# Sorting three batches' tokens by expert before the expert products of an attention and mixture-of-experts kernel

### Which function is being tuned?

```
x = x + layernorm(attention_causal(layernorm(x)))
src = layernorm(x)
f = ln1(src + attention_full(src))
gates = softmax(f @ gW + gb)                   # 8 experts
top2_scores, top2_idx = top_k(gates, 2)        # two experts a token
h = relu(f @ W1[e] + b1[e])                    # 128 -> 256, for each expert
y = h @ W2[e] + b2[e]                          # 256 -> 128
out = sum over e of w[e] * y[e]                # w is 0 outside the top two
x = x + layernorm(ln2(f + out))
```

### What does the change do?

For batches 0 to 2 each token's two experts get a place in a list that is sorted by expert and padded to tiles of 128, at most 24 tiles a batch. A new piece `rank` works out the places with products against constant matrices. GpSimd scatters each token's features to both of its places in DRAM (16 indirect DMAs a batch), and loads each tile's weights by an indirect DMA from a copy of all weights in DRAM (24 a batch). Pieces X (transposing two tiles), G (first product of a tile) and Z (second product) count half a piece, so two go to a step. SyncE stores the tiles' results, and GpSimd gathers them back (16 indirect DMAs a batch), weighs and adds them to `XF`, which replaces `acc`. A step with one half-size piece gets one product with zeros. Batch 3 keeps the dense experts, which are no longer scheduled behind those of batch 2. GpSimd's split of the maxima comes first in its step, and its indirect DMAs come last. Some buffers shrink: the rings of queries and keys from 6 to 5, that of `ys` from 6 to 3, `xTm` from two to one, and the projections' full-precision buffers to half their width.

```diff
-QRING, VRING, PRING, YRING = 6, 3, 3, 6
+QRING, VRING, PRING, YRING = 5, 3, 3, 3
...
+TILES = (2 * N // P + E - 1 + 1) // 2 * 2
+PAIRS = TILES // 2
+HALF = 0.5
+WROW = FF + 2 * D + 2
+WRING = 6
...
-            end = self.experts(b, end)
+            end = self.experts(b, 0) if b == APART_BATCH else self.sorted_experts(b, end)
...
+    def sorted_experts(self, b, t):
+        at = self.put(("moe", b, "rank"), self.step[("moe", b, "top")] + 3, False)
+        apart = 1 if batch_end(1, b) + 3 < LAST - 3 * LEAD else 2
+        for k in range(2 * NT):
+            self.put(("moe", b, "scatter", k), at + 3 + k // apart, False)
+        load = at + 3 + 2 * NT // apart
+        pieces = [("X", 0), ("X", 1)]
+        for i in range(TILES + 1):
+            if i < TILES:
+                pieces.append(("G", i))
+            if i:
+                pieces.append(("Z", i - 1))
+            if i % 2 and i // 2 + 2 < PAIRS:
+                pieces.append(("X", i // 2 + 2))
+        t = max(t, load)
+        for piece in pieces:
+            stage, n = piece
+            if stage == "X":
+                begin = load if n < 2 else max(load, self.step[("moe", b, "X", n - 2)] + 1)
+                self.put(("moe", b, "xload", n), begin, False)
+                t = max(t, begin + 3)
+            elif stage == "G":
+                begin = load - WRING + n if n < WRING else max(load, self.step[("moe", b, "Z", n - WRING)] + 1)
+                if b and n < WRING:
+                    begin = max(begin, self.step[("moe", b - 1, "Z", TILES - WRING + n)] + 1)
+                self.put(("moe", b, "wload", n), begin, False)
+                t = max(t, begin + 3, self.step[("moe", b, "X", n // 2)] + 1)
+            else:
+                t = max(t, self.step[("moe", b, "G", n)] + 1)
+            t = self.put(("moe", b, *piece), t, HALF)
+            if stage == "Z":
+                self.put(("moe", b, "zstore", n), t + 1, False)
+        for c in range(NC):
+            self.put(("moe", b, "b", c), t - 1, False)
+        begin = t + 3
+        for k in range(2 * NT + 2):
+            self.put(("moe", b, "gather", k), begin + k, False)
+        for c in range(NC):
+            done = begin + NT * (c + 1) + 2
+            self.put(("moe", b, "ln5", c), done, False)
+            self.put(("moe", b, "ln6", c), done + 5, False)
+            self.put(("moe", b, "put", c), done + 8, False)
...
+def fills(t):
+
+
+    if not 2 <= t < LAST - LEAD or sum(MAKING.get(piece[2], 0) > 0.4 for piece in side(t)) > 1:
+        return 0
     u, s = AT[t - 1]
-    return STEPS[u][s][1] != 0
+    making = max([0] + [MAKING.get(piece[2], 0) for piece in side(t)])
+    return 0 if STEPS[u][s][1] == 0 or making >= 0.6 else 1 if making > 0.5 else 2
...
+                elif stage == "rank":
+                    pe.wait_ge(sel_ready, b + 1)
+                    bank = new_narrow(piece)
+                    chosen = sel[:, :, :].rearrange("p t e -> p (t e)")
+                    n = NT * E
+                    nc.tensor.matmul(bank[:, 0:n], strict[:, :], chosen, start=True, stop=False, skip_group_check=True)
+                    for t in range(1, NT):
+                        nc.tensor.matmul(bank[:, t * E:n], every[:, :], chosen[:, 0:n - t * E], start=False,
+                                         stop=t == NT - 1, skip_group_check=True)
+                    for t in range(NT):
+                        nc.tensor.matmul(bank[:, n:n + E], every[:, :], chosen[:, t * E:(t + 1) * E], start=t == 0,
+                                         stop=t == NT - 1, skip_group_check=True)
+                    nc.tensor.matmul(bank[:, n + E:n + E + 1], strict[:, :], every[:, 0:1], start=True, stop=True,
+                                     skip_group_check=True).then_inc(vector_ready, 1)
...
+                elif stage == "X":
+                    g = PAIRS * b + piece[3]
+                    pe.wait_ge(xg_loaded[g % 2], 16 * (g // 2 + 1))
+                    bank = new_narrow(piece)
+                    for i in range(2):
+                        ins = nc.tensor.transpose(bank[:, i * P:(i + 1) * P], xg[g % 2][:, i, :], ident[:, :])
+                    ins.then_inc(scalar_ready, 1)
+                elif stage == "G":
+                    i = piece[3]
+                    g = TILES * b + i
+                    wait(pe, scalar_taken, scalar_no[("moe", b, "X", i // 2)] + 1)
+                    pe.wait_ge(wg_loaded[g % WRING], 16 * (g // WRING + 1))
+                    bank = new_narrow(piece)
+                    x = xgT[(PAIRS * b + i // 2) % 2]
+                    for f in range(2):
+                        ins = nc.tensor.matmul(bank[:, f * P:(f + 1) * P], wg[g % WRING][:, f * P:(f + 1) * P],
+                                               x[:, (i % 2) * P:(i % 2 + 1) * P], start=True, stop=True)
+                    ins.then_inc(scalar_ready, 1)
+                elif stage == "Z":
+                    i = piece[3]
+                    g = TILES * b + i
+                    wait(pe, scalar_taken, scalar_no[("moe", b, "G", i)] + 1)
+                    bank = new_narrow(piece)
+                    for f in range(2):
+                        ins = nc.tensor.matmul(bank[:, 0:D], hg[g % 2][:, f * P:(f + 1) * P],
+                                               wg[g % WRING][:, FF + f * D:FF + (f + 1) * D], start=f == 0, stop=f == 1)
+                    ins.then_inc(scalar_ready, 1)
...
+                elif stage == "rank":
+                    n, k = NT * E, b % 2
+                    if b:
+                        wait(dve, scattered, 16 * 2 * NT * b)
+                    if b > 1:
+                        wait(dve, combined, NC * (b - 1))
+                    share, count, before, begin = (tiles_e[:, i, :] for i in range(4))
+                    along = lambda x, m: x.rearrange("p (a e) -> p a e", a=1).to_broadcast([P, m, E])
+                    bank = ready(piece)
+                    V.tensor_copy(lane[:, :], bank[:, n + E:n + E + 1])
+                    ch.link(V.tensor_scalar(share, bank[:, n:n + E], 1.0 / P, 0.0, ALU.mult, ALU.add))
+                    square = compared[:, 0:E, :]
+                    ch.link(V.tensor_tensor(square, share.rearrange("p (e a) -> p e a", a=1).to_broadcast([P, E, E]),
+                                            along(number[:, 0:E], E), ALU.is_gt))
+                    ch.link(V.reduce_sum(count, square, AX.X))
+                    ch.link(V.tensor_tensor(square, before_e[:, :, :], along(count, E), ALU.mult))
+                    ch.link(V.reduce_sum(before, square, AX.X))
+                    ch.link(V.tensor_scalar(begin, before, float(P), 0.0, ALU.mult, ALU.add))
+                    V.tensor_tensor(place.rearrange("p (t e) -> p t e", e=E),
+                                    bank[:, 0:n].rearrange("p (t e) -> p t e", e=E), along(begin, NT), ALU.add
+                                    ).then_inc(vector_taken, 1)
+                    taken(piece)
+                    for of, to in ((place.rearrange("p (t e) -> p t e", e=E), where_f), (ge, gate[k])):
+                        for j in range(2):
+                            ins = V.tensor_tensor(picked[:, j, :, :], first_second[:, j, :, :], of[:, :, :], ALU.mult)
+                        ch.link(ins)
+                        ch.link(V.reduce_sum(to[:, :, :].rearrange("p j t -> p (j t)"),
+                                             picked.rearrange("p j t e -> p (j t) e"), AX.X))
+                    V.tensor_copy(where[k][:, :], where_f[:, :, :].rearrange("p j t -> p (j t)"))
+                    ch.link(V.tensor_tensor(compared[:, :, :], along(before, TILES),
+                                            number[:, :].rearrange("p (i a) -> p i a", a=1).to_broadcast([P, TILES, E]),
+                                            ALU.is_le))
+                    ch.link(V.reduce_sum(tile_e, compared[:, :, :], AX.X))
+                    ch.link(V.tensor_scalar(tile_e, tile_e, float(P), -float(P), ALU.mult, ALU.add))
+                    ch.link(V.tensor_tensor(tile_e, tile_e, lane[:, :].to_broadcast([P, TILES]), ALU.add))
+                    V.tensor_copy(wrow[k][:, :], tile_e).then_inc(places_ready, 1)
...
+                elif stage == "X":
+                    g = PAIRS * b + piece[3]
+                    if g > 1:
+                        wait(act, scalar_ready, scalar_no[("moe", (g - 2) // PAIRS, "G", 2 * ((g - 2) % PAIRS) + 1)] + 1)
+                    A.copy(xgT[g % 2][:, :], ready(piece)[:, 0:2 * P]).then_inc(scalar_taken, 1)
+                elif stage == "G":
+                    g = TILES * b + piece[3]
+                    if g > 1:
+                        wait(act, scalar_ready, scalar_no[("moe", (g - 2) // TILES, "Z", (g - 2) % TILES)] + 1)
+                    bank = ready(piece)
+                    for f in range(2):
+                        of, at = slice(f * P, (f + 1) * P), FF + 2 * D + f
```

(127 more changed lines are left out.)

101 lines of the change are left out of this document (64 added, 37 removed).

### What did one profiled run look like?

One profiled execution on the slowest core, in us unless ns is written; L12 is line 12 of the kernel. 1 busy time (PEld: TensorE's weight loads), 2 busy tenths in 40 slices (PEclk: granted clock), 3 DMA queues, 4 the chain that ended last, 5 costly groups with the idle time before them and its releaser, 6 DMA issues.

```text
span 1474.2 us, 29230 instructions
## 1 busy us (share of the span) xinstructions
PE 1370.1 (93%) x10419; PEld 506.0 (34%) x10496; DVE 1193.1 (81%) x2884; ACT 1082.9 (73%) x1789; POOL 388.9 (26%) x812
## 2 busy tenths in 40 slices
PE   4899999999999999998999988999999998999996
PEld 2332233333222222322333333333333332334564
DVE  6978888789899999999987767889999998952153
ACT  1267766776678888687799755788998987888764
POOL 4410005202410000240441250133514115212334
PEclk7679999999999999999999988999999999999998
DMA  5420010201020000021010100010020110100000
GB/s 153 115 58 20 21 45 17 61 20 33 17 60 17 10 23 17 22 60 30 17 55 20 33 20 9 17 23 22 16 58 17 34 37 20 32 4 5 18 8 15
DMA packets 51826, 47.18 MB, mean 32 GB/s; under 512 B 19936, under 2 KB 36128, under 8 KB 51680
## 3 DMA queue, kind: packets, MB, share of 16 engines
q1 hardware_dynamic: 48560, 44.04, 11.3%
q10 hardware_dynamic: 3120, 1.26, 0.3%
HBM read 24.96 MB, written 20.19 MB: 31 GB/s over the span
## 4 chain that ended last, share of the span: by engine, by line
PE 74%; DVE 14%; issue 5%; ACT 4%; POOL 3%; DMA 0%; SPq 0%; ACTq 0%; POOLq 0%; DVEq 0%
PE PS L714 23%; PE PS L670 13%; PE PS L825 8%; PE PS L836 8%; DVE mx L900 7%; PE PS L687 7%; PE PS L723 4%; PE PS L696 4%; PE PS L749 2%; ACT PR L1179 2%; PE PS L643 1%; DVE bnst L913 1%; DVE masked L897 1%; ACT PR L1183 1%; PE PS L756 1%
## 5 line engine op out<-in xcount | busy, mean ns | idle before, releaser
L900 DVE TENSOR_REDUCE mx<-PS 128x1 f32<-128x512 f32 x1280 | 804.4, 682 | 85.4 <-PE PS L670 74.8
L1179 ACT ACTIVATE PR<-PS 128x1024 f32<-128x1024 f32 (+3 forms) x541 | 494.4, 919 | 177.5 <-PE PS L696 95.6
L714 PE MATMUL PS<-PR,vsb 128*32 128x512 f32 (+3 forms) x3584 | 446.6, 571 | 0.0
L1183 ACT ACTIVATE PR<-PS 128x512 f32<-128x512 f32 (+3 forms) x710 | 359.8, 570 | 86.8 <-PE PS L687 55.0
L687 PE MATMUL PS<-Q,K 27*128 27x512 f16 (+3 forms) x1792 | 390.3, 369 | 31.8 <-DVE mx L900 14.8
L670 PE MATMUL PS<-K,Q 24*128 24x512 f16 (+3 forms) x1792 | 343.0, 375 | 17.9 <-DMA K<-k_st 6.4
L897 DVE CUSTOM_DVE_ANT_0 masked<-PS,causal 128x384 bf16<-128x384 f32 (+3 forms) x512 | 226.7, 486 | 47.1 <-PE PS L670 44.3
L670 PEld LDWEIGHTS PS<-K,Q 24*128 24x128 f16 x1792 | 87.5, 91 | 516.0 <-issue 164.1
L1389 POOL TENSOR_TENSOR acc<-acc,ys 128x256 f32<-128x256 f32 x128 | 93.7, 738 | 259.2 <-ACT ys L1272 243.5
L687 PEld LDWEIGHTS PS<-Q,K 27*128 27x128 f16 x1792 | 103.7, 91 | 125.2 <-DVE mx L900 49.6
L836 PE MATMUL PS<-w,hT 128*128 128x128 f32 x1024 | 144.6, 285 | 0.8 <-DVE mx L900 0.4
(11 more groups left out here) (154 smaller groups left out, 930.8 us busy)
## 6 DMA issues: line engine op xcount, KB each, us to landing
Q<-q_st SPq DMA_DIRECT2D x140, 48.0 KB
K<-k_st SPq DMA_DIRECT2D x140, 48.0 KB
q_st<-part SPq DMA_DIRECT2D x21, 256.0 KB, 3.0
k_st<-part SPq DMA_DIRECT2D x21, 256.0 KB, 3.6
o_st<-OS SPq DMA_DIRECT2D x256, 18.0 KB
oT<-o_st SPq DMA_DIRECT2D x7, 512.0 KB, 4.5
X<-in_L_attn_x_dram SPq DMA_DIRECT2D x4, 512.0 KB, 8.5
out_dram<-acc SPq DMA_DIRECT2D x8, 256.0 KB, 2.3
```

Of the source, the lines that this page charges most:

```text
L714: ins = nc.tensor.matmul(PS[32 * h:32 * h + 32, AC, o:CH], vsb[j % VRING][:, kt, 9 * head:9 * head + 32], PR[t % PRING][:, h, o:CH], start ...
L900: V.tensor_reduce(top, bank[:, 0:width], AX.X, ALU.max, negate=True).then_inc(vector_taken, 1)
L1179: A.activation(to[:, 2 * g:2 * g + 2, o:CH], PS[:, lo:hi + 1, o:CH], ACT.Exp).then_inc(scalar_taken, 2)
L1183: A.activation(to[:, 2 * g + hp, o:CH], PS[:, k, o:CH], ACT.Exp).then_inc(scalar_taken, 1)
```

### What were the times without the change?

| what | us |
| --- | --- |
| median of 3 runs | 1475.44 |
| lowest and highest | 1468.41, 1476.87 |
| the profiled execution, its own time | 1476.43 |
| its span in the profile | 1474.2 |
| TensorE products busy | 1370.1 (93%) |
| VectorE busy | 1193.1 (81%) |
| ScalarE busy | 1082.9 (73%) |
| GpSimd busy | 388.9 (26%) |

### Faster or slower?

The kernel now needs 4.8% more time.

The changed kernel took 1543.13 us in the median of four runs (1542.25 to 1545.09), against 1471.93 us for the kernel before (four runs, three of them those of the table above): a ratio of 1.0485, with a 95% interval of 1.0441 to 1.0528. It is slower by 71 us. The page of its profiled execution, in three lines: the span, the busy time of the engines, and the shares of the chain that ended last.

The account below looks back on a forecast made before the run. TensorE was taken to set the pace where experts run, with VectorE's floor close behind. Freed steps -48, earlier batch 3 -15, rank and selection +12, GpSimd +8 sum to -43 us: 1432 us, range 1390 to 1470.

Parts of the forecast that it names:

- Freed steps give back 0.6 us each, 48 us in all: Attention steps of batches 0 to 2: some 80 lose their expert piece and get fillers, 0.6 us each, -48 us.
- The products that make room for this: Sorted experts on TensorE: 27 us of products plus 7 for transposes and ranks, 34 instead of 72 us a batch.
- Rank and selection cost VectorE 12 us: Rank and selection work added on VectorE: about +12 us.
- GpSimd costs 8 us, in the tail: Indirect DMAs and weighted gathers meet batch 3's additions in the tail, with three ring buffers instead of six: +8 us.
- Batch 3's first half starts earlier: the tail shrinks by 15 us: Behind the last attention step: batch 3's first half of dense experts starts earlier, fitting around its front, -15 us.
- The way to end slower: Indirect DMAs hold GpSimd 500 us in all, delaying splits, half-products and sums; TensorE waits. Slower by over 1%: chance 0.13.

### Why the prediction failed

The forecast was faster by 43 us, to 1432; the kernel became slower by 71 us, to 1543.13. The main cause is GpSimd's in-order queue. The change gives it 168 indirect DMAs of about 1 us and 48 weighted additions, and bunches them: where the gathers of one batch met the scatters of the next, a step's worth took it 3.54 us while a step usually takes 2.61 us. It fell behind, its split of the maxima began 21 us after they were ready (TensorE idle 17.87 us in one piece), and its sums came late too (VectorE held for 35.2 us in three waits). With the same instructions and bytes, only the gathers of two batches spread over twice as many steps, batch 0's moved behind batch 1's scatters, and the closing norms moved with them, the kernel took 1506.84 us: 36 of the 71 us. Point by point:

- *Freed steps give back 0.6 us each, 48 us in all.* Right in kind, somewhat high: 235 loaded steps became 148, a loaded step with full attention usually takes 3.00 us and a free one 2.52, and with each step at the usual (median) length of its kind the sum fell by 38 us. A freed step falls to about VectorE's floor and no lower, as forecast: its four row maxima take VectorE 2.49 us (798.4 us for 1280). The products that make room for this were put too low: the sorted experts take TensorE 39 us a batch, transposes and ranks included, where 34 were computed.
- *Rank and selection cost VectorE 12 us.* Near: the rank holds it for 4.6 to 4.9 us a batch without a break (701.47 to 706.10 us for batch 0), 14 us for three, and the selection adds 1.5 us. What the time lost by it was not measured apart.
- *GpSimd costs 8 us, in the tail.* This step failed. GpSimd was costed only where its work meets batch 3's additions in the tail, with no sum behind the 8 us, and in the attention steps it was given nothing. In fact it set the pace at attention steps 316 to 320 of 448 (30 us over the usual lengths) and at 386 and 387 (14 us), and in part of the extra 21 us at steps 224 to 255: with SyncE issuing the scatters and weight loads, those steps lost 11 us less. Its busy share, 34% of the span, hides this, since the work comes in bursts of 30 to 90 us.
- *Batch 3's first half starts earlier: the tail shrinks by 15 us.* It did start earlier, and the tail still grew from 89.8 to 103.1 us. Moving the closing norms of batch 2 eight steps later gained only 3 us. With 14 of batch 2's 16 gathers left out, on top of the other repairs, the tail fell from 101.7 to 85.6 us. So GpSimd's rate held it: 2.2 us for a gather with its weighing and adding, between sums of 0.75 us.
- *Not in the sum:* SyncE's copy of the weights and clearing of the lists, issued just ahead of the load of a unit's queries and keys, cost 10 us at attention step 38. Issued two steps later, the kernel took 1531.08 us, 12 us less.
- *The way to end slower* (each indirect DMA holds GpSimd for about 3 us, so that splits and batch 3's sums come late: 1510 us) named the right queue and, with the late split, one of the right waits. The other, VectorE held by the sums of batches 0 and 1, it didn't name, and its price was wrong: an indirect DMA takes 0.97 to 1.01 us on the engine, with 0.30 us to the next, 1.3 us. Even at that price the bursts sufficed.

The added DMA traffic, 88.72 MB for 47.18, isn't the cause: with the gathers spread, and with the scatters and weight loads issued by SyncE as plain DMAs, the same bytes moved and the kernel was 36 and 33 us faster. An indirect DMA is over on GpSimd before its data has landed: 0.97 us there for a weight load, 3.5 us from issue to landing. The Trainium skill, on the page "Perfetto Trace Analysis" (DMA Instruction — SWDGE (GPSIMD)), says that the profiler's end of such an instruction is the end of descriptor generation and not of the transfer. This trace agrees. In this kernel it is the issue time that has to be summed per step, and the landing that has to be hidden; the schedule did only the second.

With the copy, the spread gathers and the later norms repaired, the kernel takes 1490.28 us, still 1.0155 of before. The steps then take as long as before (1297 us), so the 38 us freed are used up by what stays. By the trace that is in part the ranks on VectorE and batch 0's scatters between the norms (steps 224 to 255 are still over the usual length by 25.7 us, 7.3 before); the rest are smaller waits, which were not taken apart. The tail keeps 12 us. Whether sorting can pay here at all was not shown.

### What carries over to other kernels?

Cost an in-order side engine by stretches of a few steps, not by its share of the span: sum what each step puts on it and compare with the step's length, above all where the end of one batch meets the start of the next. Putting urgent work first within its step doesn't help once the engine is whole steps behind: the split stood first in its step here and began 21 us after its data were ready. A large copy that nobody waits for is issued just behind the loads that somebody waits for, not ahead.

### What did the runs show of the hardware?

An indirect DMA of 128 rows held GpSimd for the same time whether a row has 512 or 2,056 bytes: 1007 and 996 ns for the scatters and gathers, 972 ns for the weight loads. Clearing a list in DRAM, one plain DMA of 1.5 MB read from a single small tile, held SyncE's queue for 3.9 to 5.7 us in each of three issues.
